# Expert weights loaded and centred within the attention, and the last two chunks' steps in another order

**Trace summary.** One profiled execution on the slowest core, in us unless ns is written; L12 is line 12 of the kernel. 1 busy time (PEld: TensorE's weight loads), 2 busy tenths in 40 slices (PEclk: granted clock), 3 DMA queues, 4 the chain that ended last, 5 costly groups with the idle time before them and its releaser, 6 DMA issues.

```text
span 622.0 us, 12383 instructions
## 1 busy us (share of the span) xinstructions
PE 502.7 (81%) x2976; PEld 393.1 (63%) x2976; DVE 450.5 (72%) x2249; ACT 362.1 (58%) x868; POOL 336.7 (54%) x369
## 2 busy tenths in 40 slices
PE   4889999999999999999985148889899268888730
PEld 3677777787776877778763036777777156666520
DVE  2667788988888888888988616767776087878780
ACT  2456666766567665666654245766666067777740
POOL 0010215745556554665666740777777526667775
PEclk9999999999999999999997559988898678998655
DMA  6300001000011000110051354555332045545310
GB/s 178 117 1 3 0 1 36 32 23 27 28 35 36 23 23 28 36 35 28 27 166 41 112 132 102 156 144 133 103 101 65 21 113 149 139 138 146 96 45 1
DMA packets 54677, 43.84 MB, mean 70 GB/s; under 512 B 10825, under 2 KB 48409, under 8 KB 54608
## 3 DMA queue, kind: packets, MB, share of 16 engines
q1 hardware_dynamic: 45392, 25.98, 15.8%
q0 software_dynamic: 9216, 17.07, 8.2%
HBM read 22.73 MB, written 22.35 MB: 72 GB/s over the span
## 4 chain that ended last, share of the span: by engine, by line
PE 43%; DVE 15%; issue 13%; POOL 12%; SPq 6%; ACT 5%; DMA 3%; ACTq 1%; POOLq 0%; DVEq 0%
PE value_sum L565 8%; POOL partial_rows L454 8%; PE turned L545 8%; PE scores L467 4%; PE scores L469 4%; PE scores L468 4%; POOL out_dram L454 4%; PE work L574 2%; SPq L355 2%; DVE raw_max L960 2%; SPq L348 2%; PE value_sum L467 2%; PE value_sum L469 1%; PE value_sum L468 1%; DVE stats L986 1%
## 5 line engine op out<-in xcount | busy, mean ns | idle before, releaser
L421 POOL DMA_INDIRECT routed_rows<-x,place x128 | 124.4, 972 | 61.2 <-issue 34.7
L454 POOL DMA_INDIRECT out_dram<-row_out,row_in x80 | 78.7, 983 | 46.7 <-ACT row_out L870 23.4
L454 POOL DMA_INDIRECT partial_rows<-row_out,row_in x80 | 78.7, 983 | 46.2 <-issue 23.2
L752 ACT ACTIVATE probs<-scores,minus_max 128x1024 f32<-128x1024 f32 x64 | 71.6, 1119 | 32.4 <-DVE minus_max L962 32.0
L960 DVE TENSOR_REDUCE raw_max<-scores 128x1 f32<-128x1024 f32 x64 | 78.1, 1220 | 17.0 <-PE scores L469 16.7
L763 ACT COPY pT<-turned 128x512 f32<-128x512 f32 x64 | 37.5, 586 | 78.1 <-PE turned L545 77.6
L1271 DVE BATCH_NORM_STATS2 row_stats<-scores 128x6 f32<-128x128 f32 x160 | 44.9, 293 | 49.8 <-PE scores L690 49.8
L850 ACT ACTIVATE normed<-scores,row_rstd 128x128 f32<-128x128 f32 x160 | 45.7, 369 | 59.6 <-DVE row_rstd L1260 58.0
L860 ACT ACTIVATE actT<-turned,g_cols 128x128 f32<-128x128 f32 x160 | 60.5, 466 | 18.9 <-PE turned L704 18.9
L545 PE MATMUL turned<-ident,probs 128*128 128x128 f32 x512 | 66.6, 273 | 2.8 <-ACT probs L752 2.7
L545 PEld LDWEIGHTS turned<-ident,probs 128*128 128x128 f32 x512 | 59.2, 141 | 12.7 <-ACT probs L752 5.6
(11 more groups left out here) (225 smaller groups left out, 1177.8 us busy)
## 6 DMA issues: line engine op xcount, KB each, us to landing
row_in<-routed_rows SPq DMA_DIRECT2D x160, 66.0 KB
partial_in<-partial_rows SPq DMA_DIRECT2D x80, 64.0 KB
x_tok<-in_L_attn_x_dram SPq DMA_DIRECT2D x8, 512.0 KB, 4.2
routed_rows<-pad_row SPq DMA_DIRECT2D x32, 66.0 KB, 1.8
routed_rows<-x,place POOLq DMA_INDIRECT x128, 2.3
partial_rows<-row_out,row_in POOLq DMA_INDIRECT x80
out_dram<-row_out,row_in POOLq DMA_INDIRECT x80
partial_rows<-pad_row SPq DMA_DIRECT2D x16, 64.0 KB
```

What stands on the lines that cost most here:

```text
L421: pool.indirect_dma_start(routed[s], bass.IndirectOffsetOnAxis(ap=place[rows_buffer(C)][:, t, s:s + 1], axis=0), x1[rows_buffer(C)][:, t, ...
L454: pool.indirect_dma_start(target, bass.IndirectOffsetOnAxis(ap=index, axis=0), row_out[g % OUT_BUFFERS][:, t, :], None, bounds_check=size ...
L752: act.activation(probs[s % 2][:], scores[s % 2][:].rearrange("p a b -> p (a b)"), ACT.Exp, bias=minus_max[:, s % 2:s % 2 + 1], accum_out=t ...
```

**Timings so far.**

| what | before |
|---|---|
| time, median of 3 runs | 624.89 us (623.83 to 627.11) |
| profiled execution, its time and its span | 623.79 us, 622.0 us |
| PE (TensorE) busy | 502.7 us, 81% |
| DVE (VectorE) busy | 450.5 us, 72% |
| ACT (ScalarE) busy | 362.1 us, 58% |
| POOL (GpSimd) busy | 336.7 us, 54% |

**Task.**

```python
def reference(x, w_q, b_q, ..., Wr, br, W1, b1, g1, be1, W2, b2):
    # attention, one head, D = 128, x is (8, 1024, 128) float32
    q, k, v = x @ w_q.T + b_q, x @ w_k.T + b_k, x @ w_v.T + b_v
    attn = softmax(q @ k.T / sqrt(D))
    x = layernorm(x + (attn @ v) @ w_out.T + b_out)
    # router: 16 experts, 2 per token
    probs = softmax(x @ Wr + br)
    topk_w, topk_idx = top_k(probs, 2)
    topk_w = topk_w / clip(sum(topk_w), 1e-9)
    # each expert: 128 -> 128 -> 128
    h = gelu(layernorm(x @ W1[e] + b1[e], g1[e], be1[e]))
    y = sum over the 2 picks of topk_w * (h @ W2[e] + b2[e])
    return layernorm(x + y)
```

**Change tried.** The transfers of the expert weights go ahead of the wait for the biases, and their space is no longer shared with the attention's buffers. The sums for the means move into the last two steps of batch 0, and the centring into the eight steps of batch 1, four experts a step. At the end, the last chunk's value product, output product and sums (`weigh(A)`, `attend(A)`, `attention_rows(A)`) move ahead of the last but one chunk's ranks and places. Three of the four slot-1 scatters of chunk B - 2 move behind the slot-0 scatters of A, and chunk B gets a row buffer of its own.

```diff
-        x1 = [sb(f"x1_{i}", [P, CHUNK, ROW]) for i in range(3)]
-        place = [sb(f"place{i}", [P, CHUNK, 2], U32) for i in range(3)]
+        x1 = [sb(f"x1_{i}", [P, CHUNK, ROW]) for i in range(4)]
+        place = [sb(f"place{i}", [P, CHUNK, 2], U32) for i in range(4)]
...
+        weights = sb("weights", [P, 2, E, H])
...
-        weights = sb2("weights", [P, 2, E, H])
...
         def rows_buffer(C):
-            return 2 if C == A else C % 2
+            return {B: 2, A: 3}.get(C, C % 2)
...
+            for i, w in enumerate((w_1, w_2)):
+                sp.dma_start(weights[:, i, :, :], w.rearrange("e i h -> i e h")).then_inc(weights_in, 16)
             sp.wait_ge(bias_ready, 1)
...
-            sp.wait_ge(scores_ready, NB * TILES)
-            for i, w in enumerate((w_1, w_2)):
-                sp.dma_start(weights[:, i, :, :], w.rearrange("e i h -> i e h")).then_inc(weights_in, 16)
...
                 if C:
                     scatter(C - 1, 0)
+                if 1 <= C < B - 1:
                     scatter(C - 1, 1)
+            scatter(B - 2, 1, range(0, 1))
             scale(B)
             scatter(B - 1, 0)
             scale(A)
             scatter(B, 0)
             scatter(A, 0)
+            scatter(B - 2, 1, range(1, CHUNK))
             for C in (B - 1, B, A):
                 scatter(C, 1)
...
             attend(B, 0)
             attend(B, 1)
+            weigh(A, 0)
+            weigh(A, 1)
             rank_picks(B - 1)
-            for r in range(CHUNK):
-                weigh(A, r)
+            weigh(A, 2)
+            weigh(A, 3)
+            attend(A, 0)
+            attend(A, 1)
             pe.wait_ge(rank_taken, B)
             rank_picks(B)
-            attend(A, 0)
-            attend(A, 1)
...
-                    pe.wait_ge(centred, 1)
+                    pe.wait_ge(centred, 4)
...
-                    pe.wait_ge(centred, 2)
+                    pe.wait_ge(centred, 8)
...
                     route_step(s // CHUNK, j % CHUNK)
+                    if n == 1:
+                        centre(j // 4, j % 4)
+
+            def centre(i, quarter):
+
+                act.wait_ge(means_ready, i + 1)
+                for e in range(quarter * E // 4, (quarter + 1) * E // 4):
+                    a = act.activation(weights[:, i, e, :], weights[:, i, e, :], ACT.Identity,
+                                       bias=weight_mean[:, i, e:e + 1])
+                a.then_inc(centred, 1)
...
             exponent_of_logits(B)
-            centre(0)
             normalise(A)
...
             take_rows(0)
-            centre(1)
...
-                    if n == 0 and j == 6:
+                    if n == 0 and j == 5:
                         split_biases()
+                    if n == 0 and j >= 6:
+                        weight_means(j - 6)
...
             place_rows(B - 1)
-            weight_means(0)
             pick_experts(B)
+            attention_rows(A, 0)
+            attention_rows(A, 1)
             take_ranks(B)
             place_rows(B)
-            attention_rows(A, 0)
-            attention_rows(A, 1)
             pick_experts(A)
...
-            weight_means(1)
             dve.wait_ge(table_pe, 1)
```

More of the change, by code:

```diff
@@ L183, in sb2 @@
             return sb(name, shape, dt, late)
-        weights = sb2("weights", [P, 2, E, H])
-        assert 2 * H * E <= 8 * S
         row_in = [sb2(f"row_in{i}", [P, CHUNK, ROW]) for i in range(ROW_BUFFERS)]
@@ L416, in low_inputs, with scatter @@
                                    ALU.subtract).then_inc(x_lo_ready, 1)
-            def scatter(C, s):
+            def scatter(C, s, tiles=range(CHUNK)):
                 pool.wait_ge(place_ready, C + 1)
-                for t in range(CHUNK):
+                for t in tiles:
                     pool.indirect_dma_start(
@@ L818, in _ @@
                 batch(n)
[L819 to L825, removed]
             exponent_of_logits(B - 1)
```

**After the run.** Run time went down by 1.0%.

The changed kernel took 619.25 us, the median of 8 runs (618.38 to 621.07), against 625.58 us of the kernel before beside it (8 runs, 622.45 to 628.92). The ratio is 0.990, with an interval of 0.9877 to 0.9922, so it is faster by 4.9 to 7.7 us. The two traces therefore differ by only 2.7 us in their spans, and they are read stage by stage here, not by their ends.

What follows compares the result with a forecast made beforehand. Bound by TensorE, ScalarE close behind, to about 325 us, then by a serial chain through VectorE, GpSimd and the transfer queue to GpSimd's first delivery; 624.9 - 7.5 + 3 = 620.4 us, predicted 620.5, range 616.5 to 625.

Steps and rivals of the forecast that it cites:

- two terms of the sum behind them: Off: 3 us for the second weights' centring behind the pads; on: 3 us for centring and weight sums in the attention.
- GpSimd's first delivery sets the end of the first expert phase: From 389 us GpSimd issues back to back until that phase ends, so whatever reaches its first delivery reaches the end.
- the choice of B starts 2.5 us sooner: Last chunks: without the 2.28 us weight sum, and with GpSimd's power about 3 us earlier, the choice starts about 2.5 us sooner.
- the wait for A's power covered behind it is worth 2 us: Last chunks: with the last chunk's product, sums and power ahead of the ranks, its wait is covered, 2 us more.
- the second centring cost 3 us: Behind the pads: ScalarE centres the second weights 4.7 us ahead of the second group's copy; 3 of these are counted as saved.
- the added centring would cost 2 us: Second batch's attention: four centring operations in each of eight steps, about 1.2 us a step, mostly fitting ScalarE's idle time; 2 us.
- the two weight sums 1 us: First batch: the two weight sums moved onto VectorE there are priced at 1 us.
- all the added 14 us could lengthen the attention: Strongest opposing case: ScalarE's 9.5 us and the 4.6 us of sums lengthen the attention, about 631 us; slower had chance 0.12.

Runs made afterwards that it cites:

- second trace of the changed kernel: The changed kernel run once more without further change, beside the kernel before (624.37 us): median 619.50 us, ratio 0.9927 (0.9904 to 0.9951).

**Why the prediction was right, and which of its terms were not.**

The forecast was 620.5 us, 4.4 us faster. The kernel became 6.3 us faster in the first comparison (619.25 against 625.58 us) and 4.9 us in the second (619.50 against 624.37). The direction and the size hold, but in part by luck: two terms of the sum behind them, one of each sign and 3 us each, were both too large and cancelled.

The main cause of the shorter time is a shorter chain through the last two chunks: the conversion of the counts that the pads wait for came 4.07 us sooner behind the attention's last row maximum (VectorE's last maximum over scores), at 25.57 us in place of 29.64. Of these, 2.55 us were gained at B's expert choice. It had two gates that ended within 0.1 us of each other, VectorE's sum over the weights (its mean written from 332.39 us) and GpSimd's power (until 332.51 us), and the change takes both away. Another 1.43 us were gained from there to A's choice, as A's sums and power now go ahead of B's ranks. With the weights' work moved early and the old order kept, VectorE idled 2.46 us for the power and the pads came as before (29.64). With the new order and the sum left in place, B's choice came 0.15 us sooner and the pads 2.41, nearly all of it gained on the way to A's choice. The times go the same way: ratios of 0.998 and 0.9991 for the halves (new order, early weights), 0.990 and 0.9927 for the whole.

- That GpSimd's first delivery sets the end of the first expert phase: right. The groups follow each other 5.15 us apart in both traces, and 4.52 us gained at the first delivery were 4.40 at the last of the phase. In the second phase the trace of after lost 1.7 us of it again, with a granted clock of 0.88 in place of 0.93 from 504 to 560 us; in a second trace of the changed kernel the part behind the first delivery took 232.30 us, against 232.68 before, so the loss does not come with the change each time.
- That the choice of B starts 2.5 us sooner, and the wait for A's power covered behind it is worth 2 us, 4.4 in all: nearly right in size. Measured behind the last row maximum, it was 2.55 us to B's choice, 1.43 from there to A's, and 4.07 in all. With three of GpSimd's scatters put back ahead of its power for B, B's choice stood where it had been before the change (15.38 against 15.41 us).
- That the second centring cost 3 us between the pads and the first delivery: it did delay the second group's copy, but the term was mis-sized. The way from the pads to the first normalised rows fell from 30.06 to 27.68 us, and with the second centring put back it was 30.32; in a second trace of the changed kernel it was 29.29, as the second group's rows landed 0.7 us later behind the pads there and the second product took 1.66 us in place of 1.16. But the prediction took this to reach the first delivery whole, and it did not. With ScalarE's 4.8 us gone, TensorE idled 1.98 us between its first products and the first normalised rows, its clock fell from 2.4 to 1.2 GHz behind that, and the next products took 2.08 us in place of 1.16. The way on to the first delivery grew from 12.41 to 14.10 us, and 0.7 us of the 3 were left in that trace. In the second trace of the changed kernel none were left: the whole way from the pads to the first delivery took 43.70 us against 42.47 before, and with the early weights in the old order it took 42.98. With transposes added in that idle time the products stayed at 1.16 us and the way from the first normalised rows to the first delivery took 12.30 us.
- That the added centring would cost 2 us and the two weight sums 1 us: mis-sized. The attention's last step came 0.24 us later than before. Two kernels that differ in this work, one with it early and one without, both with a like fall of the clock in the first batch (0.58 and 0.51), began their last row maximum at 318.87 and 318.88 us. ScalarE's idle time ahead of the transposes' copies shrank by 8.6 us over nine steps, and the steps did not grow with it: single row maxima came up to 1.02 us later than before beside the sums and up to 0.41 later beside the centring, and the row maximum right behind each of these peaks was only 0.11 and 0.14 us later.
- That all the added 14 us could lengthen the attention, and the time be 631 us: this did not come, by the same 0.24 us.

So 7.5 us off and 3 us on were forecast. Measured in the traces were, from the last row maximum to the first delivery, 4.8 us off in the first trace of the changed kernel and 2.9 in the second, and 0.24 on ahead of it. The medians gained more, 4.9 to 7.7 us by the interval of the first comparison and 3.1 to 6.0 by the second. Each trace is one execution with its own falls of the clock, and where the rest of the gain in the medians comes from stays open.

**What to carry to other kernels.**

Where a step waits for two things that end together, taking one away can show nothing (0.00 and 0.15 us here), and both together can be worth much (2.55 us); look at both releasers before an edit is dropped. An engine's in-order queue is a gate of its own: a 1 us operation behind three transfers that nobody was waiting for put the pads 1.9 us later. Work moved into an engine's idle time on a stretch that another engine bounds can be free (here 14 us for 0.24), and where a pipeline fills, TensorE may wait in place of the engine that was freed and lose its clock, as it did here, so what is left of a removed wait is read at the first delivery and not at the first step.

**What the runs showed of the hardware that was not expected.**

The granted clock of TensorE fell to half behind 1.98 us without work, at the start of the expert phase, in each of the four traces that had this idle time: by products of 2.08 us in the changed kernel twice, with the early weights alone, and with the scatters put back, there for one product only. With 14 transposes in its place it did not fall, nor before the change, where the idle time was 1.49 us.

The clock also fell in the middle of the attention's first batch, in some executions and not in others. At 32 us two kernels stood at the same instructions, and the stretch to 35 us shows these rows (stretch, length, busy us of PE, PEld, DVE, ACT and POOL with their counts, granted clock, DMA share, GB/s), first in the changed kernel, then in the one with the new order alone:

```profile
32.00:35.00 3.00, 2.94 (x19) 2.39 (x18) 2.17 (x6) 0.90 (x2) 0.00 (x0) 1.00 0.00 0
```

```profile
32.00:35.00 3.00, 3.00 (x9) 2.31 (x10) 1.19 (x5) 0.00 (x0) 0.00 (x0) 0.51 0.00 0
```

The clock of 0.51 put all of the attention behind it 1.5 us later: the row maximum at 27.33 us was level with before's, and from the one at 39.73 us on all came 1.5 to 1.7 us later. It was 0.58 and 0.56 with the early weights alone and with the scatters put back, and 1.00 before and with the second centring put back. In the second trace of the changed kernel itself it was 0.66 from 29 to 32 us. So a single trace's span is no measure of a change of this size, and the stages were compared from the last row maximum on. In the Trainium skill, "TensorE: Matmul & The Clock Gate", Part 1 (The HAM clock gate) has it that the number of slow matmuls at a start varies from run to run of one kernel. The two traces of the changed kernel (1.00 and 0.66) show such a difference too, in the midst of the kernel and not at its start.
